# The row of slot numbers in a one-hot sort: 16-bit against 32-bit storage

### What does this kernel compute?

```python
def _L1_gnn_ref(x, edge_index, edge_type, B, A, W0):
    src, tgt = (edge_index[0], edge_index[1])
    out = x @ W0.T
    W = jnp.einsum('rk,kod->rod', A, B)
    for r in range(5):
        h = x @ W[r].T
        msg = jnp.where((edge_type == r)[:, None], h[src], jnp.float32(0))
        out = out + jax.ops.segment_sum(msg, tgt, num_segments=n_nodes)
    return out

def _L2_gnn_ref(feats_n, edges, weight):
    hs, ts = (edges[0], edges[1])          # hs = src, ts = dst
    deg = jax.ops.segment_sum(jnp.ones_like(hs, dtype=feats_n.dtype), hs, num_segments=n)
    sqrt_d_inv = deg ** (-0.5)
    scaled = sqrt_d_inv[:, None] * feats_n
    agg = jax.ops.segment_sum(scaled[ts], hs, num_segments=n)
    msg = sqrt_d_inv[:, None] * agg
    return jax.nn.relu(msg @ weight.T)

h = jnp.maximum(_layernorm(x, axis=-1), 0.0)
x = x + _L1_gnn_ref(h, edge_index, edge_type_5, ...)
h = jnp.maximum(_layernorm(x, axis=-1), 0.0)
x = x + _L2_gnn_ref(h, edge_index, L2_gnn_weight)
```

### What was edited?

`iota_ns`, the row of slot numbers, becomes a 32-bit float row in place of a 16-bit one and takes 416 words of each partition in place of 208; the two things behind it in the same allocation move by 208 words. The comparison at L590 reads it and still writes a 16-bit row. One comparison of 25x416 (L774) and the iota that fills it (L258) use it too, once each.

```diff
-        iota_ns = A4[:, 6304:6304 + NS // 2].bitcast(F16)
-        tnI2 = A4[0:1, 6512:6512 + NS].bitcast(I32)
+        iota_ns = A4[:, 6304:6304 + NS]
+        tnI2 = A4[0:1, 6720:6720 + NS].bitcast(I32)
@@
-            one16 = A4[0:EP, 6928:7128].bitcast(F16)
+            one16 = A4[0:EP, 7136:7336].bitcast(F16)
```

### Where does the old version spend its time?

The page is one execution under the profiler, slowest core; times in us unless marked ns, Lnnn a source line. Parts: engine busy times, 40 slices in busy tenths (PEclk is TensorE's granted clock), DMA queues, the critical chain, the costliest instruction groups (busy, mean ns, idle before and its releaser), DMA issues. The chain is left out here.

```text
span 3730.6 us, 37198 instructions
## 1 busy us (share of the span) xinstructions
PE 1760.5 (47%) x10383; PEld 1461.1 (39%) x10384; DVE 2132.2 (57%) x4988; ACT 375.5 (10%) x448; POOL 2190.0 (59%) x2250
## 2 busy tenths in 40 slices
PE   2335555222764665555333333535555454455554
PEld 1234444111762343444233333334455433345443
DVE  7563333788766778785211111526777672567767
ACT  1000000110322000000100000112121101112111
POOL 0677777000650677776577776277777307777760
PEclk8555555555886778787656565767787785778777
DMA  2555444000453311211111113344444214444430
GB/s 60 143 128 138 125 124 120 17 0 16 148 146 93 89 52 52 52 52 46 57 52 52 53 53 45 97 131 122 119 127 123 58 51 133 125 120 123 123 100 18
DMA packets 220816, 325.10 MB, mean 87 GB/s; under 512 B 39468, under 2 KB 146213, under 8 KB 220655
## 3 DMA queue, kind: packets, MB, share of 16 engines
q0 software_dynamic: 80192, 192.68, 20.0%
q1 hardware_dynamic: 132975, 116.72, 10.9%
q10 hardware_dynamic: 7488, 13.63, 1.4%
HBM read 271.66 MB, written 52.02 MB: 87 GB/s over the span
## 5 line engine op out<-in xcount | busy, mean ns | idle before, releaser
L1472 POOL DMA_INDIRECT A<-tab,i x832 | 845.2, 1016 | 460.4 <-issue 252.5
L1277 POOL DMA_INDIRECT A<-tab,A x832 | 801.2, 963 | 411.3 <-issue 253.0
L1301 PE MATMUL ps<-A 128*128 128x128 f32 x1664 | 362.9, 407 | 547.3 <-DMA A<-tab,A 542.9
L1301 PEld LDWEIGHTS ps<-A 128*128 128x128 f32 x1664 | 334.8, 308 | 582.8 <-issue 582.8
L641 POOL DMA_INDIRECT A<-tab,A x416 | 425.7, 1023 | 202.3 <-issue 126.5
L1521 PE MATMUL ps<-A 128*128 x1664 | 268.1, 328 | 186.9 <-DVE A L1586 157.4
L1592 DVE TENSOR_TENSOR A<-A,ps 128x1024 f32<-128x1024 f32 x104 | 126.8, 1219 | 379.9 <-DMA A<-tab,i 379.5
L1322 DVE TENSOR_SCALAR A<-iota_row,A 128x128 f32<-128x128 f32 x416 | 90.8, 308 | 430.8 <-PE ps L1301 417.9
L1521 PEld LDWEIGHTS ps<-A 128*128 128x128 f32 x1664 | 248.0, 237 | 197.5 <-issue 197.4
L1538 PE MATMUL ps<-A 128*128 128x128 f32 x1664 | 277.1, 335 | 48.4 <-ACT A L1490 29.6
L1538 PEld LDWEIGHTS ps<-A 128*128 128x128 f32 x1664 | 258.3, 245 | 68.2 <-issue 60.3
(11 more groups left out here) (371 smaller groups left out, 3160.0 us busy)
## 6 DMA issues: line engine op xcount, KB each, us to landing
spill<-A SPq DMA_DIRECT2D x52, 512.0 KB, 3.3
A<-spill SPq DMA_DIRECT2D x52, 512.0 KB, 4.0
A<-dl_dram SPq DMA_DIRECT2D x104, 256.0 KB
A<-tab,A POOLq DMA_INDIRECT x1248, 2.6
A<-dl_dram ACTq DMA_DIRECT2D x52, 256.0 KB, 3.4
A<-tab,i POOLq DMA_INDIRECT x832
A<-tab SPq DMA_DIRECT2D x3, 1600.0 KB, 13.4
tab<-A SPq DMA_DIRECT2D x5, 768.0 KB, 8.5
```

The lines of the kernel that those rows point to most:

```text
L1277: g.indirect_dma_start(out=rows_b[n % 4][:, k, :], out_offset=None, in_=table, in_offset=bass.IndirectOffsetOnAxis(ap=idx[:, s:s + 1], axis=0)
L1301: last = pe.matmul(psf[:, ds(tiles[k], P)], oh_b[n % 2][:, k * P:(k + 1) * P], rows_b[n % 4][:, k, :], start=False, stop=False, skip_group ...
L1472: g.indirect_dma_start(out=rows_b[n % NROW][:, k, :], out_offset=None, in_=tab3, in_offset=bass.IndirectOffsetOnAxis(ap=i3[:, s:s + 1], ax ...
```

### How fast was the old version?

| what | value |
|---|---|
| median of 3 executions | 3735.24 us |
| the profiled execution's own time | 3732.47 us |
| its span | 3730.6 us |
| busy: POOL, DVE, PE | 2190.0 us (59%), 2132.2 us (57%), 1760.5 us (47%) |
| L641 POOL gathers of the L0 walk: busy, mean, median of one | 425.7 us, 1023 ns, 944 ns (x416, starts 109.7 to 660.9 us) |
| the same, idle before them | 202.3 us, of which 75.9 us before the first and 126.5 us "issue", about 0.30 us each |
| L1277 POOL gathers of the L1 walk in 1235 to 1720 us: mean of one | 980 ns (948 ns in the L2 walk, 1900 to 2300 us) |
| L718 DVE, idle before it | 296.3 us, for the DMA of the gathered rows (x52) |
| DVE busy in 1235 to 1720 us | 402.50 of 485 us |

### What was expected?

The prediction took POOL's gathers to pace both sorting walks, with DVE's own time hidden. L0's 11 us plus L1's 5 us made 16 us, less 2 for groups that fall otherwise, giving 3749 us; range 3732 to 3764 us.

### What happened to the run time?

The kernel now needs 1.2% more time.

The changed kernel takes 3780.32 us against 3734.25 us, a ratio of 1.012 (95% interval 1.0105 to 1.0135): 46.1 us slower. The forecast had the direction and too small a size: 3749 against 3735.24 us, 14 us.

A forecast was written before the change was run, and what follows sets the result against it.

The forecast's parts named there:

- The walks are paced by POOL, DVE's own time is hidden: Both sorting walks: POOL's gathers set the pace; DVE waits 296.3 us in L0, 86.4 us in L1, so its added time stays hidden.
- The comparison grows from 319 to 425 ns: L590's 416-wide comparison: one 32-bit side makes each of 400 about 0.11 us longer, 0.32 us a group in L0, 0.64 in L1.
- A gather can be held up at two points, early and late: POOL's gathers, 0.94 us undisturbed: each seems to need something from DVE's side early and late, so DVE instructions can delay it.
- L0, 36 groups x 0.32 us = 11 us: L0 walk: L711 ends 0.32 us later, so the gather it holds up ends 0.32 us later in each of 36 groups, 11 us.
- L1, an estimate of 0.1 us for each of 49 groups = 5 us: L1 walk: the longer hold catches more gathers, estimated at 0.1 us for each of 49 groups, 5 us.
- The way to the other side: L0 walk: L711 slips behind a gather's late need, costing 0.4 not 0.64 us; 8 us back, 3727 us; chance of faster 0.13.

### Why was the prediction right in direction and wrong in size?

The main cause of the 46.1 us: POOL's indirect gathers, which pace the L0 and the L1 edge walk, are held up longer and more often by DVE when its 416-wide comparison reads a 32-bit row from SBUF. The gathers sum to 47.7 us more (13.3 in L0, 34.4 in L1 with L2). The cause is not that DVE is busier: with the row in PSUM the comparison took the same 425 ns and the kernel 3716.28 us, 64 us less than the changed one.

The table gives, for each kernel, the mean length of one comparison in the L1 walk and the time of one column of the sort there, how the sum of all gathers of L0, L1 and L2 moved against 1226.9 us before, and how the kernel's time moved against the runs of the kernel before that were taken with it:

| kernel | comparison, us a column | gathers | time |
|---|---|---|---|
| changed | 423 ns, 0.79 | +47.7 us | +46.1 us |
| changed, one-element copy behind each comparison | 432 ns, 0.85 | +27.6 | +26.5 |
| 32-bit row in the L0 walk only | 430 ns in L0, 316 ns in L1 | +7.9 | +14.4 |
| 16-bit row, two such copies | 337 ns, 0.80 | -6.9 | -6.0 |
| 16-bit row, one such copy | 322 ns, 0.74 | -10.6 | -8.2 |
| changed, without the second short one-hot row | 440 ns, 0.57 | -16.9 | -20.1 |
| 16-bit row in PSUM | 424 ns, 0.78 | -19.0 | -16.8 |

The gathers' sum, from one profiled execution each, tells the time to within 7 us in each of the seven; the length of the comparison or of the column does not.

- **The walks are paced by POOL, DVE's own time is hidden: right.** Two one-element copies behind each of the 400 comparisons brought a column from 0.68 to 0.80 us, as much DVE time as the change adds, and the kernel was 6.0 us faster, not 48 us slower.
- **The comparison grows from 319 to 425 ns: right,** 423 ns in L1 and 427 ns in L0. The 425 ns came from a comparison with 25 partitions and the 32 bits on the output side, so it was an analogy, and it held.
- **A gather can be held up at two points, early and late: borne out in the main.** An undisturbed gather takes 0.94 us. While the L0 walk sorts, the changed kernel has 41 gathers of 0.98 us or more; 39 ended 0.11 to 0.13 us after a DVE instruction (held late), the other two about 0.82 us after one (held early). In its L1 walk, of 187 such gathers 119 ended about 0.12 us after a comparison, 48 about 0.82 us after a DVE instruction, and some 20 fit neither.
- **L0, 36 groups x 0.32 us = 11 us: right.** The gather beside the 1024-wide comparison (L711) went from 1.58 to 1.94 us, the L0 walk's gathers grew by 13.3 us (31 of them were held by L711 until it was done before, 33 after), and with 32 bits in that walk alone the kernel was 14.4 us slower.
- **L1, an estimate of 0.1 us for each of 49 groups = 5 us: the step that failed.** It measured 33.3 us, 33.3 / 49 = 0.68 us a group. The gathers of the L1 walk that a comparison held late rose from 74 to 119, and what these took beyond 0.944 us rose from 9.3 to 35.3 us. The estimate gave neither a count nor a length for these meetings.

  The meetings are not scattered. A gather that is held late ends 0.12 us after a comparison, wherever that one falls, and the next gather starts 0.30 us later. If another comparison is running or starting at that moment, it holds the new gather early and the comparison after it holds it late, so that the gather and its issue span two columns: 1.06 + 0.30 = 2 x 0.68 us before (71 gathers within 0.03 us of 1.06), 1.28 + 0.30 = 2 x 0.79 us after (74 gathers within 0.03 us of 1.28), and 1.40 + 0.30 = 2 x 0.85 us with a one-element copy behind each comparison. So each such gather got longer by twice what the column grew, 0.22 us, and 74 of them by some 16 us (an estimate from these counts). The rest is in other gathers, up to 1.38 us long, that the longer comparison caught. The pattern itself could be seen in the trace of the kernel before.

  Why the longer comparison matters beside the rhythm can be read from the same lines. After a late hold the next gather starts 0.42 us after the comparison's end. With a comparison of 0.42 us and 0.79 us a column, that is 0.05 us after the next comparison's start. With one of 0.32 us and 0.80 us a column (16 bits, two copies behind each comparison) it would be 0.06 us ahead of it; no gather of two columns is found there, and the mean stayed at 970 ns. No run tests this condition by itself, and why the gathers at 0.57 us a column with 32 bits sank below those of the kernel before stays open in the L1 walk.
- **The way to the other side,** L711 slipping behind the late point of a gather, did not come about with the change itself, but it is what a shift can do: one more short copy on DVE behind each comparison of the changed kernel took the L0 walk's gathers from 439.0 to 420.5 us, and only 4 of them were then held by L711 to its end, not 33.

The Trainium skill, in "SBUF — State Buffer", section "SBUF: two separate sides" (its part on a bandwidth-pool intuition has the figure), says that DVE in a two-port mode and GpSimd take turns on one pair of SBUF ports, each for its whole instruction, and that a DMA issued from GpSimd then waits until about 115 ns past DVE's end. By that rule, the traces agree for the late point: 0.11 to 0.13 us here in most cases. The early point with about 0.82 us is not on the page, and a lock over whole gathers is not what the traces show: in the changed kernel a comparison that started at 1412.63 us, in the middle of a gather, kept its 0.42 us. "VectorE: DVE Perf Modes", section "Why PSUM operands drop a tier", says that an operand in PSUM rules the two-port modes out. By that rule, the run with the row in PSUM should free POOL, and it did: no gather of its L1 walk took more than 1.03 us.

### What carries over to other kernels?

Where GpSimd issues indirect gathers back to back and paces a stage, look at the length of its single gathers (median against mean and maximum) before looking at DVE's slack: here DVE work that was fully hidden lengthened them, and a wider type on a hidden DVE operand cost 46 us. The remedy that worked here was to move the constant operand to PSUM, not to make the DVE instruction shorter: with the 16-bit row in PSUM the comparison took 425 ns, as long as with 32 bits, and the kernel was 0.5% faster than before. Where both engines run in fixed rhythms, do not guess a cost per group: read one period of the timeline, count how often it occurs, and lay the changed lengths into it.

### What did the runs show that was not expected?

- More work on DVE made the kernel faster: one one-element copy per comparison gave 8.2 us, all of it in the L0 walk. It shifted the 1024-wide comparison (L711) against the gathers: before, 31 of the gathers beside the sort ended just behind it, with the copy none did.
- A 416-wide comparison of 16-bit numbers read from PSUM takes as long as one of 32-bit numbers read from SBUF (425 and 423 ns).
- A copy of one element is 0.14 us long in the records but moves the following DVE instruction by only 0.06 us.
- Where they meet, DVE can be the one that is held up: without the second short one-hot row, a comparison that mostly takes 0.42 us took 0.53 us beside a gather.
